# The copy of the turned probabilities moved ahead of the exponentials on ScalarE

**Profiler page.** How to read it: one execution, slowest core, us unless ns; L and a number is a source line. 1 busy time by engine, 2 the same in 40 slices (tenths; PEclk the granted TensorE clock), 3 DMA queues, 4 the chain that set the end, 5 groups by cost and what they waited for, 6 DMA issues and landing times.

```text
span 895.6 us, 37263 instructions
## 1 busy us (share of the span) xinstructions
PE 779.8 (87%) x15938; PEld 683.3 (76%) x15938; DVE 632.6 (71%) x1490; ACT 601.0 (67%) x998; POOL 537.2 (60%) x958
## 2 busy tenths in 40 slices
PE   5889999999998999899999989998986862899960
PEld 3778778888887889798899888897864641799950
DVE  3768868888889787877777787778777674344424
ACT  3667766888886887788788878777963320466630
POOL 2435665667666776578577547764773355277770
PEclk9999999999999999999999999999998987899995
DMA  7594496611100000000000000000000001233328
GB/s 211 215 264 100 100 214 155 155 33 35 30 24 17 18 18 7 5 25 15 5 13 24 6 6 18 18 7 9 21 14 7 16 31 46 74 108 107 109 72 284
DMA packets 75922, 59.03 MB, mean 66 GB/s; under 512 B 6160, under 2 KB 68496, under 8 KB 75504
## 3 DMA queue, kind: packets, MB, share of 16 engines
q1 hardware_dynamic: 71216, 47.21, 19.8%
q0 software_dynamic: 4544, 9.45, 3.1%
HBM read 24.62 MB, written 29.92 MB: 61 GB/s over the span
## 4 chain that ended last, share of the span: by engine, by line
PE 60%; DVE 17%; ACT 11%; POOL 5%; issue 5%; DMA 2%; SPq 0%; POOLq 0%; DVEq 0%
PE ps L33 10%; PE ps L34 10%; PE ps L35 10%; PE ps L400 7%; PE ps L377 5%; PE ps L388 4%; PE ps L411 4%; POOL y_rows L1156 3%; PE ps L437 3%; PE ps L516 2%; PE ps L415 2%; DVE a_o_lo L780 2%; ACT L631 2%; ACT f_h L631 2%; ACT a_prob L612 1%
## 5 line engine op out<-in xcount | busy, mean ns | idle before, releaser
L1075 POOL TENSOR_TENSOR a_prob<-a_prob,a_rtotal 128x512 f32<-128x512 f32 x128 | 132.4, 1055 | 42.0 <-DVE a_rtotal L776 41.8
L780 DVE TENSOR_TENSOR a_o_lo<-ps,a_o_hi 128x1024 f16<-128x1024 f32 x64 | 78.1, 1221 | 55.2 <-ACT a_o_hi L621 55.0
L602 ACT ACTIVATE a_qT<-ps 128x1024 f32<-128x1024 f32 x64 | 65.9, 1030 | 63.9 <-PE ps L35 63.8
L1156 POOL DMA_INDIRECT y_rows<-a_pT,a_early x78 | 74.7, 957 | 38.2 <-issue 22.3
L612 ACT ACTIVATE a_prob<-a_prob 128x512 f32<-128x512 f32 x128 | 75.7, 623 | 31.1 <-DVE a_prob L766 31.1
L377 PEld LDWEIGHTS ps<-a_kT,a_qT 64*64 64x64 f32 x4096 | 74.5, 136 | 12.7 <-issue 8.8
L766 DVE TENSOR_TENSOR a_prob<-ps,a_top 128x512 f32<-128x512 f32 x128 | 82.5, 686 | 2.2
L763 DVE TENSOR_REDUCE a_top<-ps 128x16 f32<-128x1024 f32 x64 | 77.7, 1214 | 8.4 <-PE ps L377 8.4
L621 ACT ACTIVATE a_o_hi<-ps 128x1024 f16<-128x1024 f32 x64 | 65.6, 1026 | 26.3 <-PE ps L400 25.7
L377 PE MATMUL ps<-a_kT,a_qT 64*64 64x64 f32 x4096 | 74.7, 220 | 7.3 <-issue 7.3
L1150 POOL DMA_INDIRECT rows<-f_pay,f_at_i x64 | 65.3, 1020 | 21.2 <-issue 15.9
(11 more groups left out here) (220 smaller groups left out, 2847.3 us busy)
## 6 DMA issues: line engine op xcount, KB each, us to landing
rows<-a_early SPq DMA_DIRECT2D x16, 1056.0 KB, 9.9
a_early<-rows SPq DMA_DIRECT2D x39, 132.0 KB, 2.3
a_early<-in_late SPq DMA_DIRECT2D x10, 256.0 KB, 7.9
c_all<-in_ctxT SPq DMA_DIRECT2D x1, 2048.0 KB, 12.6
x_gated<-in_x SPq DMA_DIRECT2D x4, 512.0 KB, 8.3
f_pay<-f_pay SPq DMA_DIRECT2D x32, 64.0 KB, 1.8
x_all<-y_rows SPq DMA_DIRECT2D x8, 256.0 KB, 5.6
c_all<-y_rows SPq DMA_DIRECT2D x8, 256.0 KB, 6.2
```

Of the source, the lines that this page charges most:

```text
L780: nc.vector.tensor_tensor(o_lo[:].rearrange("p c b s -> p b c s"), pair[2].rearrange("p b (c s) -> p b c s", c=8), o_hi[:].rearrange("p c ...
L1075: nc.gpsimd.tensor_tensor(p, p, rtotal[:, r].unsqueeze(2).to_broadcast([P, 8, S]), ALU.mult).then_inc(prob_done, 1)
L1156: nc.gpsimd.indirect_dma_start(out=yd, out_offset=bass.IndirectOffsetOnAxis(ap=xs[:, b % XS, s, P:P + 1].bitcast(U32), axis=0), in_=ys[:, ...
```

**Starting point.**

| | before |
|---|---|
| time, median of 3 | 897.66 us |
| profiled execution, its own time | 898.11 us |
| its span in the profile | 895.6 us |
| PE busy | 779.8 us (87%) |
| DVE busy | 632.6 us (71%) |
| ACT busy | 601.0 us (67%) |
| POOL busy | 537.2 us (60%) |
| chain of waits, share on PE | 60% |
| ACT idle ahead of the copy of q (L602) | 63.9 us, released by PE |
| ACT idle ahead of the exponentials (L612) | 31.1 us, released by DVE |
| ACT idle ahead of the copy of turned probabilities (L616) | 3.1 us |
| PE matmuls of the weighted sum (L400): idle before | 0.1 us |

**Reference program.**

```python
B, S, D, H, DH = 64, 64, 128, 16, 64
def attention(x, ctx, mask, wq, wk, wv, wo, bo):
    q, k, v = heads(x @ wq), heads(ctx @ wk), heads(ctx @ wv)      # 16 heads of 64
    sim = einsum('bhid,bhjd->bhij', q, k) * DH ** -0.5
    sim = where(mask[:, None, None, :], -max, sim)
    return einsum('bhij,bhjd->bhid', softmax(sim), v).merge_heads() @ wo + bo
x1 = layernorm(x + attention(x, x, mask, *sa))
x2 = layernorm(x1 + attention(x1, ctx, mask, *ca))
x3 = layernorm(x2 + gelu(x2 @ fc1 + b1) @ fc2 + b2)
x  = x + tanh(g_xattn) * x3
n  = layernorm(x)
x  = x + tanh(g_ffn) * (shared(n) + sum of the 2 best of 8 experts, by sigmoid(n @ Wr.T + rb))
```

**Modification.** In ACT's part of a step the copy of the turned probabilities of slot t-1 (`pair[2]` of PSUM to `pT`) stands right behind the copy of q of slot t+1 and ahead of the exponential's table load and the two exponentials of slot t. Until now it stood behind the exponentials and the high halves of the tokens. The instructions are the same, and those of the other engines keep their order.

```diff
                 if slot(t + 1):
                     copy_q(t + 1)
+                if slot(t - 1):
+                    copy_probs(t - 1)
                 if c is not None and slot(t):
                     load_exp_table()
                 if slot(t):
                     exponential(t, 0)
                     exponential(t, 1)
...
                 if slot(t + 2):
                     tokens_high(t + 2)
                 c = at_stage(t, 5)
                 if c is not None:
                     x_high(c)
-                if slot(t - 1):
-                    copy_probs(t - 1)
                 if slot(t + 1):
                     copy_k(t + 1)
```

**Estimate beforehand.** The prediction took PE to bound the alternating sa and ca slots; 1.3 to 1.8 us for two steps over some 23 pairs gave 30 to 41 us, so 897.66 + 36 = 934 us, range 912 to 950 us.

**Outcome.** Change in run time: +6.7%.

The changed kernel takes 958.27 us (median of 4, 950.55 to 960.67) against 897.39 us before: a ratio of 1.0673, with a 95% interval of 1.0637 to 1.071. It is 61 us slower. No instruction was added or taken away. In the profiled execution the span is 958.9 us against 895.6 us, 63.3 us more.

The account below looks back on a forecast made before the run.

Parts of the forecast that it names:

- PE bounds the two alternating steps: Where sa and ca slots take turns, PE is busy for 19.40 of 19.40 us over two steps; ACT and DVE have slack.
- the copy's early end buys nothing: The copy ends at 404.23 us; the weighted sum reading it stands on PE behind the payload's turning at 405.02 us: no gain.
- The damage passes through DVE: Late exponentials delay ACT's high halves, for which DVE's low halves wait; the normalised payload behind them on DVE comes late for PE.
- The price of a plain step: In steps without a gelu, the payload would end near 406.0 us, PE wants it at 405.02 us: PE stands about 1.1 us.
- The size for two ordinary steps: In a pair of alternating steps, PE would lose 1.3 to 1.8 us in all.
- 23 equal pairs of steps: Stage 9 is active from step 18, so some 23 pairs of steps pay, 30 to 41 us together.
- the last eight slots: Every step there has a gelu and ACT is fuller; its new wait for PE may add a few microseconds.
- The gelu step: Short wait, table load pushed by a microsecond; late low half of attention output and copy of k: 0.2 to 0.7 us.
- The late copy of k: The copy of k comes late for the next scores on PE, part of the estimated 0.2 to 0.7 us.

**Why the prediction was wrong.**

The main cause of the measured 61 us: the copy of the turned probabilities, with ACT's wait for PE ahead of it, stands in front of ACT's high halves of the tokens (`tokens_high`, a quarter of a microsecond), and DVE, which works in program order, stands until they are there. So everything behind them on DVE comes late, and PE, which had no time to spare, stands at two results of DVE: 25.0 us in all at the payload, the normalised tokens that PE turns ahead of the weighted sum (7.5 us before), and 22.9 us at the low half of the attention output (2.3 us before). With the high halves alone put ahead of the copy, and all else as changed, the kernel took 905.5 us instead of 958.3 us, two steps took 19.24 us again, as before the change, instead of 21.02 us, and the two waits were 8.0 and 8.9 us. The two delays are links of one ring of waits, closed once in two steps (one with a gelu and one plain): exponentials on ACT, row sums, feed-forward moments and low half of the output on DVE, output projection and turning on PE, the copy, exponentials and high halves on ACT, low halves and payload on DVE, PE's work up to the next turning, the copy again, and back.

What held:

- PE bounds the two alternating steps, and the copy's early end buys nothing. Before, PE was busy for 19.24 of 19.24 us, and it had stood for only 0.1 us in all ahead of the weighted sum, which reads the copy.
- The damage passes through DVE: late high halves, then late low halves, a late payload and a late low half of the attention output, at which PE stands. In the changed kernel the chain of waits runs through exactly these.
- The price of a plain step. I forecast that PE stands about 1.1 us at the payload (by the forecast's own figures 1.0 us, as 403.6 less 401.76 us is 1.8 and not 1.9 us); with the copy moved in the plain steps alone two steps took 1.01 us longer and the kernel 925.7 us, 29 us above the kernel before.
- The size for two ordinary steps. I forecast 1.3 to 1.8 us; the trace shows 1.78 us, at the upper end. That it lies inside is in part luck, as the first point below shows.

What failed, and why the time came out at 958 us instead of 934 us with an upper bound of 950 us: the sum had one term, 36 us for 23 equal pairs of steps, and nothing for the last eight slots. In the profiles, 63.3 us apart, these 23 pairs lost 51.4 us, the end 11.0 us and the start 0.9 us.

- The gelu step was priced too low, at 0.2 to 0.7 us, for a late low half of the output and a late copy of k. With the copy moved in the gelu steps alone two steps took 0.99 us longer and the kernel 940.6 us, 44 us above the kernel before. The late copy of k did not show: PE was idle ahead of the scores for 7.1 us in all, 7.3 us before. I had judged the two kinds of step apart, by the gap of 0.85 us between the end of the payload (404.17 us) and PE's need of it (405.02 us). By these terms the copy behind the exponentials, where ACT has no wait for PE, would cost 0.4 to 0.9 us in two steps (1.02 less 0.85 us, and 0.2 to 0.7 us). So placed, it cost 1.40 us, and the kernel took 937.9 us, 41 us above the kernel before. Its trace shows a ring of 20.63 us that holds the copy twice; its slack without the copies is about 0.5 us for two steps, an estimate (19.24 less 18.7 us). A delay of the gelu step goes on through DVE to the plain step and is not paid off in between.
- Some 23 pairs were to pay the same: they do not. They lost 51.4 us, 2.2 us each, and not 30 to 41 us. From slot 17 to 32 they lost 20.3 us, 2.7 us for a pair. There DVE splits the late weights between the row sums and the low half of the output, in the ring: with that splitting put one step later, where DVE was idle, 10 of the 20.3 us came back and the kernel took 948.7 us. Steps with a batch of the router lost up to 3.5 us (slot 51 to 52: 17.20 against 13.74 us). That the router's work on DVE adds to the ring in the same way fits, but was not tried.
- The last eight slots might add a few microseconds, which the sum left out: from the copy of q of slot 63 to the end 11.0 us were lost. With the copy moved in the gelu steps alone this stretch took 10.4 us longer than before, in plain steps alone 2.0 us. ACT waits 1.2 to 1.6 us ahead of each of the last three copies. A part may be the clock. The stretches with the same 622 matmuls, before and changed (columns: length, then PE, PEld, DVE, ACT and POOL busy, granted clock):

```profile
646.00:704.00 58.00, 43.86 (x622) 35.02 (x620) 39.72 (x120) 30.89 (x61) 28.46 (x60) 0.92 0.04 12
```

```profile
698.50:768.00 69.50, 50.27 (x622) 40.79 (x620) 40.56 (x120) 30.96 (x60) 28.52 (x61) 0.81 0.04 10
```

The granted clock is 0.81 instead of 0.92, and the same matmuls keep PE busy for 6.4 us longer. How much of the 11.0 us the clock makes on the path, and how much the waits, was not isolated.

**What to carry to other kernels.**

In a software-pipelined loop, look for the slack of a move in the whole ring it lengthens, counted over one turn of the loop, and not only in the gap at the next consumer: lay the chain out from an instruction to its own next occurrence, add the durations, and compare with the time the bounding engine needs for one turn. On an engine that works in program order, put short producers that another engine's queue is waiting for (here a quarter of a microsecond of high halves) ahead of long copies that nobody needs yet. Then look which rare work (here the splitting of weights) sits in the same ring: it costs little while there is slack, and up to its full length once there is none. Here the splitting, moved by one step, gave back 10 us over 15 steps, and three instructions on the feed-forward residual, 0.9 us in two steps, gave back 0.5 us.

**What the runs showed that was not expected.**

PE's clock did not react to the new gaps of the ordinary steps: with PE busy for 19.76 of 21.02 us the granted clock was 1.00, as before the change with PE busy throughout. In both kernels single stretches of 20 us inside the attention part were below that (0.91 from 520 to 540 us before, 0.83 from 560 to 580 us in the changed kernel). At the end of the attention part it was lower: in the changed kernel 0.76 from 720 to 740 us, with PE busy for 13.69 us, and 0.71 in the next 20 us, with PE busy for 15.15 us. The four executions of the changed kernel spread over 10 us (950.55 to 960.67 us), and the quickest had the highest mean clock of them (0.953 against 0.947 to 0.949).

With the moments of the feed-forward residual taken one step later on DVE, the profiled execution of the changed kernel had gained 18.8 us when it reached the copy of q of slot 63 (679.73 against 698.49 us) but only 15.5 us at the end (943.4 against 958.9 us). It gave 3.3 us back in the last part. Its granted clock was 0.68 from 720 to 740 us and 0.55 from 800 to 820 us, where PE was busy for 5.93 us; whether the clock took the 3.3 us was not tried.
